# Nine-layer audio stack on one core: a reordered row in the second attention, and merged stages ahead of the tile sort

**Profile.** The page is one execution under the profiler, slowest core; times in us unless marked ns, Lnnn a source line. Parts: engine busy times, 40 slices in busy tenths (PEclk is TensorE's granted clock), DMA queues, the critical chain, the costliest instruction groups (busy, mean ns, idle before and its releaser), DMA issues. The chain is left out here.

```text
span 4822.8 us, 78086 instructions
## 1 busy us (share of the span) xinstructions
PE 4032.2 (84%) x23175; PEld 2486.7 (52%) x23175; DVE 2673.9 (55%) x7373; ACT 2232.7 (46%) x5399; POOL 1346.8 (28%) x1756
## 2 busy tenths in 40 slices
PE   7999995788886799969999999996268888588695
PEld 4555552333334455536666666662157777256353
DVE  0566665334434132346666666664579999365464
ACT  2556553333344233335445445444068887144342
POOL 0333330100000710512222222221255554300735
PEclk8999997678777899979999999998589999698897
DMA  2400000122211211210000000001112221100233
GB/s 108 136 0 0 0 0 0 49 47 53 51 36 20 79 45 35 68 61 1 1 1 1 1 1 1 1 1 29 34 57 59 59 59 51 44 1 1 88 86 90
DMA packets 278520, 175.53 MB, mean 36 GB/s; under 512 B 144737, under 2 KB 257554, under 8 KB 277138
## 3 DMA queue, kind: packets, MB, share of 16 engines
q1 hardware_dynamic: 253954, 122.48, 9.2%
q0 software_dynamic: 24320, 49.91, 3.6%
HBM read 113.77 MB, written 74.76 MB: 39 GB/s over the span
## 5 line engine op out<-in xcount | busy, mean ns | idle before, releaser
L2600 PE MATMUL psum<-spl_table,spl_part 128*128 128x128 f32 x3360 | 405.7, 279 | 24.6 <-DVE spl_part L2680 24.6
L2600 PEld LDWEIGHTS psum<-spl_table,spl_part 128*128 128x128 f32 x3360 | 384.7, 192 | 45.3 <-DVE spl_part L2680 42.5
L2647 ACT ACTIVATE spl_line<-spl_hn,spl_coef 128x128 f32<-128x128 f32 x896 | 366.9, 484 | 0.0
L2680 DVE SCALAR_TENSOR_TENSOR spl_part<-spl_hn,spl_line 128x128 f32<-128x128 f32 x1680 | 349.3, 284 | 11.7
L1809 PE MATMUL psum<-at_both 128*128 128x128 f32 (+2 forms) x1536 | 329.7, 358 | 0.2 <-DVE at_bent L1930 0.2
L444 POOL TENSOR_SCALAR at_probs<-at_probs,at_inverse 128x371 f32<-128x371 f32 x384 | 219.8, 592 | 393.4 <-DVE at_inverse L600 393.4
L1102 DVE TENSOR_REDUCE at_qk<-psum 128x2 f32<-128x742 f32 x192 | 178.5, 931 | 270.0 <-PE psum L964 268.9
L1953 POOL TENSOR_SCALAR at_probs<-at_probs,at_inverse 128x128 f32<-128x128 f32 (+2 forms) x384 | 194.9, 521 | 466.6 <-DVE at_inverse L1917 459.1
L1809 PEld LDWEIGHTS psum<-at_both 128*128 128x128 f32 x1536 | 246.0, 190 | 111.0 <-issue 56.1
L561 ACT ACTIVATE at_probs<-at_probs,at_negmax 128x371 f32<-128x371 f32 x384 | 228.8, 597 | 157.3 <-DVE at_negmax L589 157.3
L1846 ACT ACTIVATE at_both<-psum 128x256 f32<-128x256 f32 (+2 forms) x192 | 114.7, 598 | 402.9 <-DVE at_both L1895 402.9
(11 more groups left out here) (408 smaller groups left out, 8921.7 us busy)
## 6 DMA issues: line engine op xcount, KB each, us to landing
ex_xs<-part_x SPq DMA_DIRECT2D x240, 64.0 KB, 1.9
part_y<-ex_y SPq DMA_DIRECT2D x240, 64.0 KB, 1.5
flat_qkv<-at_tok SPq DMA_DIRECT2D x48, 256.0 KB, 2.0
at_flat<-flat_qkv SPq DMA_DIRECT2D x96, 100.0 KB, 2.4
part_x<-in_zeros SPq DMA_DIRECT2D x17, 512.0 KB, 11.2
sorted_x<-in_zeros SPq DMA_DIRECT2D x14, 512.0 KB, 24.4
spl_xs<-sorted_x SPq DMA_DIRECT2D x112, 64.0 KB, 1.7
sorted_y<-spl_y SPq DMA_DIRECT2D x112, 64.0 KB
```

The lines of the kernel that those rows point to most:

```text
L2600: nc.tensor.matmul(Y[k % 2][:, 0:P], part[:, k % 2, g, :], table[:, k, P:2 * P], start=(at == 0), stop=False)
L2647: nc.scalar.activation(to[:, k % 2, g, :], hn[:, k % 2, :], ACT.Identity, scale=coef[:, k, g:g + 1], bias=coef[:, k, GRID + g:GRID + g + 1 ...
L2680: nc.vector.scalar_tensor_tensor(out=part[:, j, g, :], in0=hn[:, j, :], scalar=g / GRID, in1=line[:, j, g, :], op0=ALU.is_ge, op1=ALU.mult ...
```

**Timings so far.**

| what | value |
|---|---|
| time, median of 3 runs | 4831.44 us (4824.76 to 4842.5) |
| the profiled execution: its time, its span | 4824.57 us, 4822.8 us |
| TensorE, VectorE, ScalarE, GpSimd busy | 84%, 55%, 46%, 28% |
| second attention, 1100 to 1170 us: TensorE busy, mean granted clock | 59.61 of 70 us, 0.80 |
| the same stretch: VectorE, ScalarE busy | 28.66, 27.14 us |
| 3290 to 3305 us, in the first normalization of the tile layer: granted clock | 0.66 |
| sort: one pass over the 128 x 3072 scores (L2416) | 3.4 us |

**Reference program.**

```python
def _L1_attn_ref(x, Wq, bq, Wk, bk, Wv, bv, Wo, bo, gamma, beta):
    B, L, D = x.shape
    H, dh = (NUM_HEAD, D // NUM_HEAD)
    Q = x @ Wq.T + bq
    K = x @ Wk.T + bk
    V = x @ Wv.T + bv
    Q = Q.reshape(B * H, L, dh)        # 8 heads of 16, taken from the flat row
    ...
    attn = jax.nn.softmax(jnp.einsum('bqd,bkd->bqk', Q, K) * scale, axis=-1)
    context = jnp.einsum('bqk,bkd->bqd', attn, V)
    context = context.reshape(B, L, D)
    out = context @ Wo.T + bo
    ...

def _L2_ffn_ref(x, gamma, beta, Wd, spline_bases, spline_slopes, Wu, scale):
    ...
    mu = x.mean(-1, keepdims=True)
    var = ((x - mu) ** 2).mean(-1, keepdims=True)
    xn = (x - mu) * jax.lax.rsqrt(var + EPS) * gamma + beta
    xf = xn.reshape(N, D)
    tile_sigs = jnp.sign(Wd.mean(axis=1))
    cluster_sigs = jnp.sign(tile_sigs.reshape(C, TPC, D).mean(1))
    in_sigs = jnp.sign(xf)
    best_c = jnp.argmax(in_sigs @ cluster_sigs.T, axis=-1)
    tile_scores = (in_sigs @ tile_sigs.T).reshape(N, C, TPC)
    sc = jnp.take_along_axis(tile_scores, best_c[:, None, None], axis=1)[:, 0, :]
    local_best = jnp.argmax(sc, axis=-1)
    tidx = best_c * TPC + local_best
    h = jnp.einsum('nd,nhd->nh', xf, Wd[tidx])
    ...
```

**Modification.** In the second attention the store of the second half's context (`out1`) moves from step 4 to step 0 and is issued, with the reload, ahead of the projections; these move from steps 0, 2, 3 to steps 2, 3, 4, and their reload by head takes three transfers of eight heads instead of six of four, with one semaphore. Within a step `direct` now stands first, and `weigh` ahead of `turned`. Both score products take 32 rows (17 filled, 15 zero) instead of 17. In the tile layer one stage makes both normalizations from one centred input (the second by a closed form with EPS squared) and the signs; the sums of the weights are made in an earlier normalization stage (`ln4`). The sort folds tie-breaking and offsets into matrix products, counts blocks by rounding, and keeps its one-hot tables by tile.

```diff
--- before.py
+++ after.py
@@ -787,9 +789,9 @@
         O, M = chip.bank[6], chip.bank[7]
         STEPS = PAIRS * QT
         BEFORE = 9
-        STEP_OF = {"proj0": 0, "max1": 1, "proj1": 2, "proj2": 3, "out1": 4, "out0": 6, "max0": 7, "ctx": 8, "q0": 9,
+        STEP_OF = {"out1": 0, "max1": 1, "proj0": 2, "proj1": 3, "proj2": 4, "out0": 6, "max0": 7, "ctx": 8, "q0": 9,
                    "y": 9, "k0": 10, "q1": 11, "k1": 11}
-        OFFSET = {"proj0": 1, "max1": -1, "proj1": 1, "proj2": 1, "out1": -2, "out0": -1, "max0": 0, "ctx": -2, "q0": 1,
+        OFFSET = {"out1": -2, "max1": -1, "proj0": 1, "proj1": 1, "proj2": 1, "out0": -1, "max0": 0, "ctx": -2, "q0": 1,
                   "y": -2, "k0": 1, "q1": 1, "k1": 1}
         MISC = list(OFFSET)
@@ -864,25 +866,6 @@
         @block.sync
         def _(sp):
...
                 if there(i, kind, -2):
                     sp.wait_ge(misc_kept, uses(i, kind, "out1") + 1)
                     store_ctx(1)
@@ -892,9 +875,26 @@
                     sp.dma_start(ctok[:, 0:QT - 1, :], source[0:(QT - 1) * P, :].rearrange("(t p) c -> p t c", p=P)
                                  ).then_inc(ctx_in, 16)
                     sp.dma_start(ctok[0:LAST, QT - 1, :], source[(QT - 1) * P:T, :]).then_inc(ctx_in, 16)
+                if there(i, kind, 1):
+                    if i >= 0:
+                        sp.wait_ge(flat_in, 48 * (i + 1))
+                    for t in range(QT):
+                        sp.wait_ge(misc_kept, uses(i, kind, f"proj{t}") + 1)
+                        target = chip.flat_qkv.rearrange("(t s) c -> t (s c)", s=RPT)
+                        sp.dma_start(target[t * P:(t + 1) * P, :],
+                                     tok[:, t, :, :].rearrange("p s c -> p (s c)")).then_inc(tok_stored, 16)
+                    sp.wait_ge(tok_stored, 48 * (i + 2))
+                    if i >= 0:
+                        sp.wait_ge(qk_ready, 4 * (i + 1))
+                        sp.wait_ge(v_ready, i + 1)
+                    for t in range(QT):
+                        first = chip.flat_qkv[t * P:, :]
+                        source = bass.AP(tensor=first.tensor, offset=first.offset,
+                                         ap=[[WIDE, P], [T * WIDE, HEADS], [1, USED]])
+                        sp.dma_start(flat[:, t, :, :], source).then_inc(flat_in, 16)
                 if there(i, kind, -1):
...
@@ -980,7 +980,7 @@
                 else:
                     pe.wait_ge(max_done, STEPS * i + s)
                 for e, g in enumerate(groups):
-                    at = slice(32 * g, 32 * g + FIELD)
+                    at = slice(32 * g, 32 * g + 32)
@@ -1000,16 +1000,16 @@
 
             def row(i, kind, par):
                 for s in range(STEPS):
+                    if there(i, kind, 0):
+                        direct(i, kind, par, s)
                     for name in at_step(s)[:1]:
                         misc(i, kind, par, name)
-                    if there(i, kind, 0):
-                        direct(i, kind, par, s)
-                    if there(i, kind, lagged(s)[2]):
-                        turned(i, kind, par, s)
                     if s == 4 and there(i, kind, -1):
                         weigh(i, kind, par, 0)
                     if s == 10 and there(i, kind, -1):
                         weigh(i, kind, par, 1)
+                    if there(i, kind, lagged(s)[2]):
+                        turned(i, kind, par, s)
                     for name in at_step(s)[1:]:
                         misc(i, kind, par, name)
...
-def route_stage(nc, chip, dram):
...
+def tile_norm_stage(nc, chip, src, dst, twice):
...
+        @block.scalar
+        def _(act):
...
+            square(0)
+            for n in range(N):
+                if n + 1 < N:
+                    square(n + 1)
+                act.wait_ge(averaged, n + 1)
+                if n >= 2:
+                    act.wait_ge(scaled_twice, n - 1)
+                nc.scalar.activation(rstd[:, n % 2, :].rearrange("p (k c) -> p k c", k=2), var, ACT.Ln,
+                                     bias=chip.eps[:, 0:1]).then_inc(logged, 1)
+                nc.scalar.activation(rstd2[:, n % 2, :].rearrange("p (k c) -> p k c", k=2), var, ACT.Ln,
+                                     bias=chip.eps_squared[:, 0:1], scale=1.0 + EPS).then_inc(logged_twice, 1)
+                act.wait_ge(logged, n + 1)
+                nc.scalar.activation(rstd[:, n % 2, :], rstd[:, n % 2, :], ACT.Exp, scale=-0.5).then_inc(rooted, 1)
+                act.wait_ge(logged_twice, n + 1)
+                nc.scalar.activation(rstd2[:, n % 2, :], rstd2[:, n % 2, :], ACT.Exp,
+                                     scale=-0.5).then_inc(rooted_twice, 1)
+            act.preload_act_table(ACT.Exp)
...
+            def halves(flat):
+                return flat.rearrange("p (k c) -> p k c", k=2)
+
+            def signs(n):
+                cols = slice(n * W, (n + 1) * W)
+                dve.wait_ge(scaled_twice, n + 1)
+                nc.vector.tensor_scalar(twice[:, cols], twice[:, cols], chip.f2_gamma[:, 0:1], chip.f2_beta[:, 0:1],
+                                        ALU.mult, ALU.add).then_inc(affine, 1)
+                if n >= 2:
+                    dve.wait_ge(signed, n - 1)
+                dve.wait_ge(affine, 2 * n + 1)
+                nc.vector.tensor_scalar(pos_sig[:, n % 2, :], twice[:, cols], 0.0, None, ALU.is_gt).then_inc(affine, 1)
+                dve.wait_ge(affine, 2 * n + 2)
+                nc.vector.scalar_tensor_tensor(out=chip.in_sigs[:, cols], in0=twice[:, cols], scalar=0.0,
+                                               in1=pos_sig[:, n % 2, :], op0=ALU.is_lt,
+                                               op1=ALU.subtract).then_inc(signed, 1)
+
+            for n in range(N):
+                cols = slice(n * W, (n + 1) * W)
+                dve.wait_ge(rooted, n + 1)
+                nc.vector.tensor_tensor(halves(dst[:, cols]), cen[n % 3], halves(rstd[:, n % 2, :]),
+                                        ALU.mult).then_inc(scaled, 1)
+                dve.wait_ge(rooted_twice, n + 1)
+                nc.vector.tensor_tensor(halves(twice[:, cols]), cen[n % 3], halves(rstd2[:, n % 2, :]),
+                                        ALU.mult).then_inc(scaled_twice, 1)
+                if n >= 1:
+                    signs(n - 1)
+            signs(N - 1)
+            dve.wait_ge(signed, N)
...
+            for b in range(NBANK):
+                n0, n1 = b * PER_BANK, min((b + 1) * PER_BANK, NTILE)
+                wide = (n1 - n0) * SIGS
+
+                nc.tensor.matmul(chip.bank[b][:, 0:wide], chip.ones_bf[0:1, :], chip.tile_bias[0:1, 0:wide],
+                                 start=True, stop=False)
+                for n in range(n0, n1):
+                    mm = nc.tensor.matmul(chip.bank[b][:, (n - n0) * SIGS:(n - n0 + 1) * SIGS],
+                                          chip.in_sigs[:, n * P:(n + 1) * P], chip.sigs[:, :], start=False,
+                                          stop=(n == n1 - 1))
+                mm.then_inc(scored, 1)
             pe.wait_ge(kept, NBANK)
...
+            pe.wait_ge(step, 6)
+            nc.tensor.matmul(chip.bank[RBANKS][:, 0:TILES], chip.ones_bf[:, :], upto[:, :, NTILE - 1]).then_inc(counted, 1)
             for g in range(RBANKS):
                 tiles = slice(g * RB, (g + 1) * RB)
 
...
+                nc.tensor.matmul(chip.bank[g][:, :], chip.ones_bf[:, :], upto[:, :, tiles], start=True, stop=False)
+                nc.tensor.matmul(chip.bank[g][:, :], chip.not_before[:, :], one[:, :, tiles], start=False, stop=False)
+            pe.wait_ge(step, 11)
+            for g in range(RBANKS):
+                nc.tensor.matmul(chip.bank[g][:, :], chip.blocks_row[0:1, :],
+                                 first_blk[0:1, :].unsqueeze(2).broadcast_to([1, TILES, RB]), start=False,
                                  stop=True).then_inc(ranked, 1)
...
+            pe.wait_ge(step, 15)
             nc.tensor.matmul(chip.bank[7][:, 0:P], chip.average[:, :], diag[:, :]).then_inc(spread, 1)
...
+            then(nc.vector.tensor_reduce(best[:, :], sc[:, :, TILES:SIGS], AX.X, ALU.max))
+            then(nc.vector.tensor_tensor(onec[:, :, :], sc[:, :, TILES:SIGS], best[:, :].unsqueeze(2).broadcast_to(cl),
                                          ALU.is_equal))
...
+            split = [P, NTILE, CLUSTERS, PER_CLUSTER]
+            keyv = key[:, :, :].rearrange("p n (c m) -> p n c m", c=CLUSTERS)
+            onev = onec[:, :, :].unsqueeze(3).broadcast_to(split)
+            scv = sc[:, :, 0:TILES].rearrange("p n (c m) -> p n c m", c=CLUSTERS)
+
+            then(nc.vector.scalar_tensor_tensor(out=keyv, in0=onev, scalar=65536.0, in1=scv, op0=ALU.mult, op1=ALU.add))
             then(nc.vector.tensor_reduce(best[:, :], key[:, :, :], AX.X, ALU.max))
...
+            by_tile = [P, TILES, NTILE]
+            then(nc.vector.tensor_tensor(one[:, :, :],
```

(190 more changed lines are left out.)

26 lines of the change are left out of this document (3 added, 23 removed).

**Forecast.** Work in both places was taken as serial, with TensorE pacing the second attention. Second attention 128 plus tile stages 85 made 213 us, and 4831 - 213 = 4618; predicted 4620 us, range 4545 to 4705.

**Outcome.** The kernel now needs 4.1% less time.

The changed kernel takes 4636.32 us, the median of 4 runs (4635.83 to 4637.32), beside 4836.97 us for the kernel before on the same chip: a ratio of 0.9587 (95% interval 0.9563 to 0.9611), 200 us less.

What follows compares the result with a forecast made beforehand.

Steps and rivals of the forecast that it cites:

- The second attention: forecast 128 us: Second attention: 8.5 us taken from each of about 15 rows, 128 us in all.
- the 32-row products stream the same columns: nothing: Score products of the second attention: widening to 32 rows streams the same columns, so it was priced at nothing.
- the chain by which an earlier reload of the context: Second attention, each row: earlier reload removes the 3.3 us gap; some 12 us at half clock shrink by nearly 6.
- The prediction feared: Second attention, query transposes: later projection reload idles TensorE over 6 us, clock falls there, 4,865 us; slower 0.05.
- The tile stages: forecast 85 us: Tile stages, about 165 us before scatter: normalization, signs, weight sums and sort together save some 85 us.
- the three terms named, 30, 25 and 27: Tile stages: second normalization goes, about 30 us; signs overlap and weight sums move, 25; sort, about 27.

**Why the prediction was right in size and wrong in one step.**

The main cause of the 200 us is the second attention (126.4 of the 188.6 us between the two traces), and there the clock of TensorE: with the change the granted clock is 1.00 (2.4 GHz) from 915 to 1320 us, where before it fell to 0.50 (1.2 GHz) in each row, with a mean of 0.78 to 0.80. It takes two edits together, the score products of 32 rows and the earlier reload of the context. On the kernel before, the wider products alone took 43 us off (4834 to 4792), the earlier context alone took nothing worth counting (runs of 4818 to 4881 us, median 4874), and both together took 141 off (4693). The merged tile stages gave most of the rest: alone they took 72 us off.

- The total was right: 4620 us forecast, 4636 measured, in the range.
- The second attention: forecast 128 us, measured 126.4 between the same instructions of the two traces. A row of 34.9 us became one of 26.6: 8.3 us less, where 8.5 were forecast.
- The step that failed: "the 32-row products stream the same columns: nothing", and with it the chain by which an earlier reload of the context, which closes a gap of 3.3 us in TensorE's work, returns the clock by itself. The products do take the same time at the same clock: 0.48 us for the later pair of a step at 2.4 GHz, with 17 rows and with 32. But with 17 rows put back in the changed kernel it took 4767 us: the gap stayed closed, TensorE was busy 68.84 of 70 us, and the granted clock was 0.71 in that stretch where the full change has 1.00. All of the gain in this stage hung on the edit that was priced at nothing (644.9 us without it, 638.1 before the change). The size came out right because the forecast assumed a clock that stays up, which the wider products supplied: that part was luck.
- What was right in the mechanism: idle time ahead of the context's transposes does lower the clock, even with 32 rows. With the wider products alone the idle 3.49 us were followed by windows at 0.79 and 0.73. Filling the gap of the old kernel with products of constants took 30 us off although it added work. But it is one of two causes, and with 17 rows not the one that decides.
- The prediction feared that the projections, now reloaded later, would stop TensorE where it transposes the queries. They did not: they were copied from 1113.94 us on, and the transposes that read them began at 1115.75 without a wait.
- The tile stages: forecast 85 us, though the three terms named, 30, 25 and 27, make 82; measured 69.2 in the trace, with 4.4 given back ahead of the third attention, where the sums of the weights now are made. Two terms were too large. From the first centring product to the first score the stretch went from 88.9 to 43.6 us, 45 and not 55: ScalarE now does five functions for each of six pieces, some 1.1 us each, and VectorE ends the signs 8 us behind the last of them. The sort went from 65 to 42 us, 23 and not 27. The 14.7 us comparison fell to 5.4, as forecast. But the product of 7.8 us was moved into the six operations that write the positions, and 1.4 us of it came back there (3.9 to 5.3 us in all). And with the products that add the tie-breaking the time from the first score to VectorE's first use of the scores went from 4.1 to 8.0 us.
- The new order within a step and the reload in three transfers, made with the rest, gained nothing in this stage and cost 11 us: with 32 rows and the earlier context alone the stage took 500.8 us, with them 511.7. They cut TensorE's idle time from some 1.8 to 1.0 us a row, but its busy time for the same products at the same clock rose from some 24.0 to 25.6 us a row. No run separates the two.

Still open: what in the 17-row products lets the clock fall; why the clock with 17 rows and the earlier context was at 0.55 in the profile (0.78 with the late one), with runs in two groups, and whether fewer than 32 rows would do.

**What to carry to other kernels.**

Where the granted clock of a stage is below 1.00 while TensorE is shown as busy, look at the shape of its products and not only at its idle time; padding a contraction with zero rows to the full 32 costs no time here and can return the clock. Test such an edit by itself and together with the closing of gaps: each alone may do little, as 4792 and 4874 us beside 4834 show, where both together gave 4693. A change of several edits can come out at the forecast size for another reason than the forecast's, so undo the edit that you priced at nothing first.

**What the runs showed of the hardware.**

The clock can be at 1.2 GHz while the records show TensorE busy without a break: 3.50 of 3.50 us in three windows in a row, in the changed kernel with 17-row products (where a product ends is modelled in the records). With rows that hold only zeros added, up to 32, the same products in the same order ran at 2.4 GHz throughout the rows shown, so here the clock went by more than the recorded busy time and did not need the added rows to carry data.

The Trainium skill, page "TensorE: Matmul & The Clock Gate", in Part 1 (The HAM clock gate), says that the gate is set by how busy the engine has been recently. The runs agree for idle time: the clock fell behind the gap of 3.49 us. They differ where busy is read as the busy time of the records, since the windows above were full at 0.50; there the measurement decides.
